# Part of a fused two-layer network's split arithmetic and its last layer norm move to GpSimd, under a reordered step list

## The chip, the cores and the metric

The kernel runs on one core of one Trainium2 chip. A core has a matrix engine (TensorE, in the profile PE, its weight loads PEld), a vector engine (VectorE, DVE), an activation engine (ScalarE, ACT), a general engine (GpSimd, POOL) and an engine that here only issues DMAs (SyncE, SP). They run side by side, each its own instructions in order, and wait for one another by semaphores. The metric is the device time of one execution in microseconds; for the kernel before, the median of three runs.

## The reference

The input is `X`, 8 batches of 512 rows of 128 numbers. Four blocks follow one another, each added to its input and then layer-normed (`post-LN`, no scale or shift):

```
x = ln(x + linear_attention(x))       # 16 heads of 8, running sum of k v^T, causal, then two small matrices
x = ln(x + fp4_ffn(x))                # 128 -> 352 -> 128, silu(gate) * up; inputs and weights rounded to 4-bit blocks of 16
x = ln(x + window_attention(x))       # 16 heads of 8, rotary, softmax over the last 65 positions
x = ln(x + ternary_ffn(x))            # h = silu(x w1) * (x w2), 128 -> 512
                                      # h = gelu(h h1); h = gelu(h h2)   (512 x 512 each);  h w3, 512 -> 128
```

All is float32. The last block's 512 x 512 layers are computed to float32 accuracy with two-part operands: a value is held as a high part, rounded to a format that TensorE takes in one pass, and a low part, the value less its high part.

## The kernel before

A batch is 512 x 128, kept in SBUF as four tiles of 128 rows. Its four blocks are cut into named steps: `a_...` are the linear attention and the 4-bit network of batch j, `b_...` the window attention of batch i, `c_...` and `d_...` the last network and its layer norm, and `f_...` are fills, four matrix products each (L1149) whose result nobody reads. The list `ORDER` (L291) is the body of the program: each entry has a shift, a step name and the step's arguments. Body i runs every entry for the batch i + shift, so three or four batches are in work at a time, and the bodies are written out one after another (`all_bodies`, L368: B + 2 of them; steps of batches that don't exist are left out, and the a-steps of batch 0 stand in a separate list ahead). Every engine walks the same list and issues its own share of each step, so the list sets the order on every engine; an engine that has no share in a step passes over it. The order is written out by hand, there is no planner at run time.

The steps that the change and the prediction touch:

- `a_up` t (DVE, L743) multiplies the gate and up products of tile t. `a_quanth` half, part (DVE, `quantize`, L633 to L646) rounds half of the hidden tile to the 4-bit grid: ten instructions on 128 x 704, six in part 0 and four in part 1. `a_turnh` half (PE, L1003) transposes the rounded half and waits for it; ACT copies the transposes out (L524, L525); `a_down` (PE, L1011) is the down projection; `a_norm2` and `a_normed2` are the layer norm behind it.
- `b_max` t (PE) forms scores of a tile whose row maxima DVE takes (L786); `b_out` half (DVE, L799, L801) divides by the softmax sums; `b_norm` half (PE L1142, then DVE and POOL) is the projection and the layer norm's sums, `b_normed` half (DVE, L701) its last step, which yields `x3`.
- `c_turn` (PE, L885) transposes `x3`; ACT makes the high part (L563), DVE the low part (L812). `c_gate` o, for four blocks of 128 hidden units: six matrix products on PE (L1175 to L1179), the silu on ACT (L571), the product on DVE (L817).
- `c_hidden` n, o, part (called `d_hidden` for some o; the same code) is half of block o of hidden layer n: six matrix products on 128 x 512 (L1194, L1195, L1198), high by high, low weight by high, high weight by low. A hidden part below means these six. Behind part 1 ACT takes the GELU (L590) and, for layer 1, copies it to the high part (L567, semaphore `a_hi`); the low part is the GELU less the high part (L825, function `low`, on DVE), and layer 2's first block (o = 0) waits for the low part of each k (L1197) before it uses it. Block o + 1 of the same layer uses the other of two banks.
- `d_out` k (PE, L1205), `d_norm` (DVE sums, POOL's power) and `d_normed` are the last projection and layer norm. In `d_normed` POOL computes -mean * rstd for four tiles (L438, L440), then ACT writes x * rstd + that (L602, four instructions); SP's `store` waits for it. DVE's `d_norm` of the next batch waits for the store, because it reuses `x_out`.
- In every layer norm POOL adds eps (L431) and takes the power -1/2 (L433) of 128 x 4 or 128 x 2 numbers, between DVE's sums and DVE's last step.

In the stretch from `c_turn` on, DVE's order is: low part of the input, `a_up` 2, product 0, product 1 and low 0, `a_up` 3, product 2 and low 1, product 3 and low 2, low 3 (all of layer 0); `a_quanth` half 0; lows 0 and 1 of layer 1; `a_quanth` half 1; lows 2 and 3 of layer 1; then `a_norm2`. PE's order is gate steps with `a_gate` 2 and 3 between, a fill, hidden parts 1-0-0 to 1-2-0, `a_turnh` 0, a fill, 1-2-1 to 1-3-1, 2-0-0, `a_turnh` 1, 2-0-1, `a_down`.

## Time and profile before

| what | value |
|---|---|
| median of 3 runs | 831.57 us (830.97 to 834.63) |
| the profiled execution | 834.63 us, of which the trace's span is 832.9 us |
| PE busy | 729.0 us, 88% of the span |
| DVE busy | 518.1 us, 62% |
| ACT busy | 360.7 us, 43% |
| POOL busy | 52.2 us, 6% |

The profiled execution is the slowest of the three. Busy time is the union of an engine's instructions; PE's ends are modelled, so a busy PE may still be waiting a little between instructions. In the timeline a row is one instruction or several alike in a row, with its start and length, and in brackets the idle time of the engine ahead of it and the instruction whose semaphore ended that. In the chain of waits the last instruction is followed back through whatever released each step.

### The profile page before, as it was taken

How to read it: one execution, taken by the hardware profiler on the slowest of the kernel's cores; microseconds unless marked ns; L12 is line 12 of the kernel's file. 1: busy time of each engine (PE TensorE's matmuls, PEld its weight loads, DVE VectorE, ACT ScalarE, POOL GpSimd, SP SyncE). 2: the span in 40 equal slices, each digit the busy share in tenths (PEclk: the TensorE clock that was granted, in tenths of full speed). 3: DMA queues.
4: the chain of work that ended last, by engine and by line, in shares of the span. 5: the costliest groups of instructions: out<-in, count | busy, mean ns of one | idle time of the engine just before them, and what ended most of it. 6: DMA issues, size and time to landing. Idle time of an engine off the chain costs nothing.

```text
span 832.9 us, 28218 instructions
## 1 busy us (share of the span) xinstructions
PE 729.0 (88%) x13019; PEld 556.3 (67%) x13019; DVE 518.1 (62%) x1081; ACT 360.7 (43%) x593; POOL 52.2 (6%) x107
## 2 busy tenths in 40 slices
PE   4877778999899998999899998999899998978695
PEld 3754556677757776677667776687667775656575
DVE  5656646856667657856677656955776756844430
ACT  3333233554344533663344543662454444622252
POOL 1010000000110011000100011000100011000100
PEclk9986989999999999999999999999999999989998
DMA  7000000000000000000000000000000000000000
GB/s 231 3 14 1 2 17 4 0 2 3 4 2 26 3 4 3 26 1 4 4 1 26 3 5 2 26 2 4 4 0 26 4 3 3 13 2 2 2 13 14
DMA packets 13494, 10.54 MB, mean 13 GB/s; under 512 B 752, under 2 KB 12096, under 8 KB 13376
## 3 DMA queue, kind: packets, MB, share of 16 engines
q1 hardware_dynamic: 13376, 8.74, 3.5%
q8 instruction: 102, 1.67, 0.9%
q14 instruction: 16, 0.13, 0.1%
HBM read 6.64 MB, written 2.10 MB: 10 GB/s over the span
## 4 chain that ended last, share of the span: by engine, by line
PE 58%; DVE 28%; ACT 5%; issue 3%; POOL 2%; SPq 1%; DMA 1%; DVEq 0%; ACTq 0%; POOLq 0%
PE bank L1194 4%; PE bank L1205 4%; PE bank L1198 3%; PE bank L1195 3%; PE bank L947 3%; PE quad L1052 3%; PE bank L1175 2%; PE bank L1011 2%; DVE shared L643 2%; DVE q_amax L633 2%; PE bank L964 2%; DVE rope_c L799 2%; POOL ln_rs L433 2%; PE quad L1023 2%; PE bank L1132 2%
## 5 line engine op out<-in xcount | busy, mean ns | idle before, releaser
L1194 PE MATMUL bank<-hid_f,hh_T 128*128 128x512 f32 x256 | 109.2, 426 | 0.0
L1195 PE MATMUL bank<-hid_f,hh_T 128*128 128x512 f32 x256 | 100.8, 394 | 0.0
L1198 PE MATMUL bank<-hid_f,hh_T 128*128 128x512 f32 x256 | 100.5, 392 | 0.0
L786 DVE TENSOR_REDUCE max_w<-quad 128x16 f32<-128x1536 f32 x32 | 56.2, 1757 | 42.7 <-PE quad L1065 42.7
L1194 PEld LDWEIGHTS bank<-hid_f,hh_T 128*128 128x128 f32 x256 | 48.4, 189 | 11.9 <-issue 0.2
L1198 PEld LDWEIGHTS bank<-hid_f,hh_T 128*128 128x128 f32 x256 | 48.2, 188 | 11.0
L1195 PEld LDWEIGHTS bank<-hid_f,hh_T 128*128 128x128 f32 x256 | 48.4, 189 | 8.5
L431 POOL TENSOR_TENSOR ln_ve<-ln_mv,eps 128x4 f32<-128x4 f32 (+1 forms) x40 | 8.0, 199 | 734.5 <-DVE ln_mv L692 734.5
L825 DVE TENSOR_TENSOR hid_f<-shared,hid_f 128x512 fp32r<-128x512 f32 x64 | 42.8, 687 | 11.3 <-ACT hid_f L567 10.0
L590 ACT ACTIVATE hid_q<-bank,s_cols 128x512 f32<-128x512 f32 x16 | 11.0, 688 | 79.5 <-PE bank L1198 79.5
L558 ACT ACTIVATE hh_nat<-quad 128x1920 f32<-128x1920 f32 x16 | 28.4, 1772 | 36.2 <-PE quad L1111 36.2
L1088 PE MATMUL quad<-qT_w,shared_w 32*128 32x96 f32 (+2 forms) x1024 | 35.3, 281 | 8.2 <-ACT hh_nat L558 6.9
L567 ACT ACTIVATE hid_f<-shared 128x512 fp32r<-128x512 f32 x64 | 40.2, 628 | 5.2 <-DVE shared L817 4.2
L1088 PEld LDWEIGHTS quad<-qT_w,shared_w 32*128 32x128 f32 x1024 | 31.8, 192 | 15.0 <-ACT hh_nat L558 10.8
L817 DVE SCALAR_TENSOR_TENSOR shared<-bank,s_cols,shared 128x512 f32<-128x512 f32 x32 | 24.0, 751 | 24.0 <-ACT shared L571 16.3
L590 ACT ACTIVATE shared<-bank,s_cols 128x512 f32<-128x512 f32 x32 | 21.9, 686 | 32.4 <-PE bank L1198 32.4
L433 POOL TENSOR_TENSOR ln_rs<-ln_ve,minus_half 128x4 f32<-128x4 f32 (+1 forms) x40 | 35.4, 884 | 3.1
L799 DVE RECIPROCAL rope_c<-bank 128x256 f32<-128x256 f32 x16 | 28.1, 1754 | 10.6 <-PE bank L1132 10.4
L1175 PE MATMUL bank<-xT_f,w_T 128*128 128x512 f32 x64 | 33.1, 518 | 1.5 <-ACT xT_f L563 0.7
L947 PE MATMUL bank<-shared 128*128 128x128 f32 x256 | 32.8, 283 | 0.0
L518 ACT ACTIVATE shared_w<-bank 128x352 f32<-128x352 f32 x28 | 13.0, 464 | 44.4 <-PE bank L993 44.4
L1052 PE MATMUL quad<-shared_w,qT_w 32*32 32x384 f32 (+2 forms) x1024 | 31.5, 481 | 0.0
(223 smaller groups left out, 1658.4 us busy)
## 6 DMA issues: line engine op xcount, KB each, us to landing
...
```

Source lines behind the costliest of these rows:

```text
L433: nc.gpsimd.tensor_tensor(ln_rs[k][:, tiles], ln_ve[:, k, tiles], minus_half[:, tiles], ALU.pow).then_inc(l_rstd[k], 1)
L567: act.activation(hid_f[layer][:, 0, o, :], h_f[:, n % NK, :], ACT.Copy).then_inc(a["hi"], 1)
L786: dve.tensor_reduce(max_w[:, t, :, :], by_head(quad).rearrange("p r m k n -> p r m (k n)"), AX.X, ALU.max, negate=True).then_inc(v["max"], 1)
L799: dve.reciprocal(den, sums[:, L // 2:L]).then_inc(v["rden"], 1)
L825: dve.tensor_tensor(hid_f[layer][:, 1, o, :], h_f[:, o, :], hid_f[layer][:, 0, o, :], ALU.subtract).then_inc(v[f"lo{layer + 1}"], 1)
L947: last = pe.matmul(bank[SCORE_BANK[t % 2]][:, u * P:(u + 1) * P], kx_a[:, c, :, :].rearrange("p m n -> p (m n)"), qx_a[:, c, :, :].rearran ...
L1052: pe.matmul(ps[:, :, first:, :], qT_w[rows, c * C:(c + 1) * C], kx_w[rows, c - WC + first:c + 1, :, :].rearrange("p k m n -> p m k n"), st ...
L1088: pe.matmul(quad[:, r, at[k]:at[k + 1]], kx_w[rows, c, :, :].rearrange("p m n -> p (m n)"), qT_w[rows, c * C:c * C + at[k + 1] - at[k]], s ...
L1175: pe.matmul(ps, w[:, 0, k, :], xT_f[:, 0, :], start=True, stop=False)
L1194: pe.matmul(ps, w[:, 0, k, :], x[:, 0, k, :], start=(k == 0), stop=False)
L1195: pe.matmul(ps, w[:, 1, k, :], x[:, 0, k, :], start=False, stop=False)
L1198: last = pe.matmul(ps, w[:, 0, k, :], x[:, 1, k, :], start=False, stop=(k == NK - 1))
```

## The change

- Layer 1's low part (`low` with layer 1, four subtractions of 128 x 512 per batch) goes from DVE to POOL, into a new POOL step `c_hidden`; PE waits for it on a new semaphore `g_lo`. Layer 0's stays on DVE.
- `d_normed` goes to POOL altogether: two instructions on 128 x 512, (x - mean) and then the product with rstd, both with the second operand broadcast along the row. ACT's four instructions and POOL's two small ones go, with the tiles `minus_one` and `ln_bias`.
- `ORDER` is another list. It is cut at another place (its bodies start at hidden part 1-3-1, so B + 1 of them do), and steps are moved against one another: `f_quad` 1 and 2 stand behind `a_gate` 1, ahead of `c_turn`; `f_ffn` 1 stands ahead of `b_norm` 0; `a_gate` 3 stands behind `c_gate` 2 and `a_up` 3 behind `c_gate` 3; `a_turnh` 0 stands behind hidden part 1-3-0 and `a_turnh` 1 behind 2-0-1; the `d_hidden` parts and `d_out` stand earlier, `a_values` 0 ahead of `b_max` 2. The entries are otherwise the same 91.

```diff
@@ -138,8 +138,6 @@
         ln_mv = [sb(f"ln_mv{k}", [P, NT, 2]) for k in range(4)]
         ln_ve = sb("ln_ve", [P, 4, NT])
         minus_half = sb("minus_half", [P, NT])
-        minus_one = sb("minus_one", [P, NT])
-        ln_bias = sb("ln_bias", [P, NT])
         eps = sb("eps", [P, NT])
         ln_go = sb("ln_go", [P, 1])
         ln_rs = [sb(f"ln_rs{k}", [P, NT]) for k in range(4)]
@@ -226,9 +224,9 @@
             "xTw", "vxa", "vxw", "qTw", "kxw", "maxT", "exp", "xTf", "silu_f", "gelu1", "gelu2", "hi")}
 
         v = {n: sem("v_" + n) for n in (
-            "sta", "sca", "qx", "hid4", "qh", "rope", "kxw", "max", "split", "rden", "yw", "xlo", "h0", "lo1", "lo2")}
-        g_negated = sem("g_negated")
-        g_bias = sem("g_bias")
+            "sta", "sca", "qx", "hid4", "qh", "rope", "kxw", "max", "split", "rden", "yw", "xlo", "h0", "lo")}
+        g_centred = sem("g_centred")
+        g_lo = sem("g_lo")
         vx_zero = sem("vx_zero")
         l_step = [sem(f"l_step{k}") for k in range(4)]
         l_var = [sem(f"l_var{k}") for k in range(4)]
@@ -289,24 +287,23 @@
 
 
         ORDER = [
-            (0, "a_turnq"), (-1, "b_normed", 0), (-1, "b_out", 1), (0, "a_gate", 0), (-1, "f_quad", 0), (0, "a_up", 0),
-            (-1, "b_norm", 1), (-1, "f_ffn", 1), (0, "a_gate", 1), (-1, "b_normed", 1), (0, "a_up", 1), (-1, "c_turn"),
-            (0, "a_gate", 2), (0, "a_up", 2), (-1, "c_gate", 0), (0, "a_gate", 3), (-1, "c_gate", 1), (0, "a_up", 3),
-            (-1, "c_gate", 2), (-1, "c_gate", 3), (-1, "f_quad", 1), (-1, "c_hidden", 1, 0, 0), (0, "a_quanth", 0, 0),
-            (-1, "c_hidden", 1, 0, 1), (0, "a_quanth", 0, 1), (-2, "d_normed"), (-1, "c_hidden", 1, 1, 0),
-            (-1, "c_hidden", 1, 1, 1), (-1, "c_hidden", 1, 2, 0), (0, "a_turnh", 0), (0, "a_quanth", 1, 0),
-            (-1, "f_quad", 2), (0, "a_quanth", 1, 1), (-1, "c_hidden", 1, 2, 1), (-1, "c_hidden", 1, 3, 0),
-            (-1, "c_hidden", 1, 3, 1), (-1, "c_hidden", 2, 0, 0), (0, "a_turnh", 1), (-1, "c_hidden", 2, 0, 1),
-            (0, "a_down"), (1, "a_turn"), (-1, "c_hidden", 2, 1, 0), (1, "a_proj", 0), (-1, "c_hidden", 2, 1, 1),
-            (0, "a_norm2"), (0, "b_turn"), (1, "a_proj", 1), (0, "a_normed2"), (0, "b_proj"), (0, "b_values", 0),
-            (-1, "d_hidden", 2, 2, 0), (0, "b_values", 1), (1, "a_scores", 0), (1, "a_scores", 1), (0, "b_turnqk"),
-            (1, "a_scores", 2), (1, "a_scores", 3), (0, "b_max", 0), (1, "a_state", 0), (-1, "d_hidden", 2, 2, 1),
-            (0, "b_max", 1), (1, "a_state", 1), (-1, "d_hidden", 2, 3, 0), (0, "b_max", 2), (1, "a_values", 0),
-            (-1, "d_hidden", 2, 3, 1), (1, "a_values", 1), (0, "b_max", 3), (0, "b_split"), (-1, "d_out", 0),
-            (-1, "d_out", 1), (1, "a_y", 0), (1, "a_y", 1), (-1, "d_out", 2), (-1, "d_out", 3), (-1, "d_norm"),
-            (1, "a_y", 2), (1, "a_y", 3), (0, "b_turnm"), (1, "a_norm"), (0, "b_score", 0), (0, "f_ffn", 0),
-            (0, "b_score", 1), (0, "b_weigh", 0), (0, "b_score", 2), (1, "a_normed"), (0, "b_weigh", 1), (1, "a_quant"),
-            (0, "b_out", 0), (0, "b_norm", 0), (0, "b_weigh", 2),
+            (-1, "c_hidden", 1, 3, 1), (0, "a_quanth", 1, 0), (-1, "c_hidden", 2, 0, 0), (-1, "c_hidden", 2, 0, 1),
+            (0, "a_quanth", 1, 1), (0, "a_turnh", 1), (-1, "c_hidden", 2, 1, 0), (0, "a_down"), (-1, "c_hidden", 2, 1, 1),
+            (1, "a_turn"), (-1, "d_hidden", 2, 2, 0), (-1, "d_hidden", 2, 2, 1), (1, "a_proj", 0), (0, "b_turn"),
+            (1, "a_proj", 1), (0, "a_norm2"), (0, "a_normed2"), (0, "b_proj"), (0, "b_values", 0),
+            (-1, "d_hidden", 2, 3, 0), (0, "b_values", 1), (1, "a_scores", 0), (1, "a_scores", 1), (0, "b_turnqk"),
+            (1, "a_scores", 2), (1, "a_scores", 3), (0, "b_max", 0), (1, "a_state", 0), (-1, "d_hidden", 2, 3, 1),
+            (0, "b_max", 1), (1, "a_state", 1), (-1, "d_out", 0), (1, "a_values", 0), (0, "b_max", 2), (1, "a_values", 1),
+            (-1, "d_out", 1), (0, "b_max", 3), (1, "a_y", 0), (1, "a_y", 1), (-1, "d_out", 2), (0, "b_split"),
+            (-1, "d_out", 3), (1, "a_y", 2), (1, "a_y", 3), (0, "b_turnm"), (-1, "d_norm"), (1, "a_norm"), (1, "a_normed"),
+            (0, "b_score", 0), (0, "f_ffn", 0), (0, "b_score", 1), (0, "b_weigh", 0), (0, "b_score", 2), (1, "a_quant"),
+            (0, "b_weigh", 1), (0, "b_out", 0), (0, "f_ffn", 1), (0, "b_norm", 0), (0, "b_weigh", 2), (0, "b_normed", 0),
+            (0, "b_out", 1), (1, "a_turnq"), (1, "a_gate", 0), (0, "f_quad", 0), (1, "a_up", 0), (0, "b_norm", 1),
+            (1, "a_gate", 1), (0, "f_quad", 1), (0, "f_quad", 2), (0, "b_normed", 1), (1, "a_up", 1), (0, "c_turn"),
+            (1, "a_gate", 2), (0, "c_gate", 0), (1, "a_up", 2), (0, "c_gate", 1), (0, "c_gate", 2), (1, "a_gate", 3),
+            (0, "c_gate", 3), (1, "a_up", 3), (0, "c_hidden", 1, 0, 0), (0, "c_hidden", 1, 0, 1), (0, "c_hidden", 1, 1, 0),
+            (-1, "d_normed"), (0, "c_hidden", 1, 1, 1), (0, "c_hidden", 1, 2, 0), (0, "c_hidden", 1, 2, 1),
+            (0, "c_hidden", 1, 3, 0), (1, "a_quanth", 0, 0), (1, "a_quanth", 0, 1), (1, "a_turnh", 0),
         ]
 
         FILL = 4
@@ -366,7 +363,7 @@
                     steps[name](idx, *which)
 
         def all_bodies(steps):
-            for i in range(B + 2):
+            for i in range(B + 1):
                 body(steps, i)
 
         def since(eng, s, count):
@@ -421,7 +418,6 @@
             nc.gpsimd.memset(f4_nat[:, :], 0.0).then_inc(zeroed, 1)
             nc.gpsimd.memset(minus_half[:, :], -0.5)
             nc.gpsimd.memset(eps[:, :], EPS)
-            nc.gpsimd.memset(minus_one[:, :], -1.0)
             nc.gpsimd.memset(max_hl[:], 0.0).then_inc(zeroed, 1)
 
             def rstd(i, k, part=0):
@@ -432,12 +428,20 @@
                 pool.wait_ge(l_var[k], n + 1)
                 nc.gpsimd.tensor_tensor(ln_rs[k][:, tiles], ln_ve[:, k, tiles], minus_half[:, tiles], ALU.pow).then_inc(l_rstd[k], 1)
 
+            def c_hidden(i, n, o, part):
+                if n == 1 and part == 1:
+                    pool.wait_ge(a["hi"], 2 * NK * i + NK + o + 1)
+                    nc.gpsimd.tensor_tensor(hid_f[1][:, 1, o, :], h_f[:, o, :], hid_f[1][:, 0, o, :],
+                                            ALU.subtract).then_inc(g_lo, 1)
+
             def d_normed(i):
 
                 pool.wait_ge(l_rstd[3], i + 1)
-                nc.gpsimd.tensor_tensor(ln_bias[:, :], ln_mv[3][:, :, 0], minus_one[:, :], ALU.mult).then_inc(g_negated, 1)
-                pool.wait_ge(g_negated, i + 1)
-                nc.gpsimd.tensor_tensor(ln_bias[:, :], ln_bias[:, :], ln_rs[3][:, :], ALU.mult).then_inc(g_bias, 1)
+                nc.gpsimd.tensor_tensor(x_out[:, :, :], ln_r[3][:, :, :], ln_mv[3][:, :, 0:1].to_broadcast([P, NT, P]),
+                                        ALU.subtract).then_inc(g_centred, 1)
+                pool.wait_ge(g_centred, i + 1)
+                nc.gpsimd.tensor_tensor(x_out[:, :, :], x_out[:, :, :], ln_rs[3][:, :].unsqueeze(2).to_broadcast([P, NT, P]),
+                                        ALU.mult).then_inc(l_step[3], 1)
 
             def a_weights(j, g):
                 if g == HH_TURNED - 1:
@@ -445,7 +449,7 @@
                     nc.gpsimd.memset(vx_w[:, :, :], 0.0).then_inc(vx_zero, 1)
 
             STEPS = {"a_weights": a_weights, "a_norm": lambda j: rstd(j, 0), "b_norm": lambda i, half: rstd(i, 2, half), "a_norm2": lambda j: rstd(j, 1),
-                     "d_norm": lambda i: rstd(i, 3), "d_normed": d_normed}
+                     "d_norm": lambda i: rstd(i, 3), "d_normed": d_normed, "c_hidden": c_hidden}
             pool.wait_ge(zeroed, 2)
             pool.wait_ge(wq_step, 10)
             nc.gpsimd.memset(vx_a[:, :, :], 0.0).then_inc(vx_zero, 1)
@@ -584,7 +588,7 @@
                         act.activation(act_warm[:, :], ident[:, 0:1], ACT.Gelu)
                     return
                 if n == 1:
-                    act.wait_ge(v["lo1"], NK * i + o + 1)
+                    act.wait_ge(v["lo"], NK * i + o + 1)
                 act.wait_ge(p[f"h{n}"], NK * i + o + 1)
                 dst = h_f[:, o, :] if n == 1 else hid2_f[o]
                 act.activation(dst, bank[HIDDEN_BANK[o % 2]][:, :], ACT.Gelu,
@@ -596,14 +600,7 @@
             def a_weights(j, g):
                 turn_copies(g, g + 1)
 
-            def d_normed(i):
-                act.wait_ge(g_bias, i + 1)
-                for t in range(NT):
-                    last = act.activation(x_out[:, t, :], ln_r[3][:, t, :], ACT.Identity, bias=ln_bias[:, t:t + 1],
-                                          scale=ln_rs[3][:, t:t + 1])
-                last.then_inc(l_step[3], 1)
-
-            STEPS = {"d_normed": d_normed, "a_weights": a_weights, "a_turn": a_turn, "a_proj": a_proj, "a_values": a_values, "a_y": a_y, "a_turnq": a_turnq, "a_gate": a_gate, "a_turnh": a_turnh,
+            STEPS = {"a_weights": a_weights, "a_turn": a_turn, "a_proj": a_proj, "a_values": a_values, "a_y": a_y, "a_turnq": a_turnq, "a_gate": a_gate, "a_turnh": a_turnh,
                      "b_turn": b_turn, "b_values": b_values, "b_turnqk": b_turnqk, "b_split": b_split, "b_turnm": b_turnm,
                      "b_score": b_score, "c_turn": c_turn, "c_gate": c_gate, "c_hidden": c_hidden, "d_hidden": c_hidden}
             prologue(STEPS)
@@ -819,19 +816,14 @@
                 if o >= 1:
                     low(i, o - 1)
 
-            def low(i, o, layer=0):
-
-                dve.wait_ge(a["hi"], 2 * NK * i + NK * layer + o + 1)
-                dve.tensor_tensor(hid_f[layer][:, 1, o, :], h_f[:, o, :], hid_f[layer][:, 0, o, :],
-                                  ALU.subtract).then_inc(v[f"lo{layer + 1}"], 1)
+            def low(i, o):
+
+                dve.wait_ge(a["hi"], 2 * NK * i + o + 1)
+                dve.tensor_tensor(hid_f[0][:, 1, o, :], h_f[:, o, :], hid_f[0][:, 0, o, :], ALU.subtract).then_inc(v["lo"], 1)
 
             def c_hidden(i, n, o, part):
-                if part == 1:
-                    return
-                if n == 1:
-                    low(i, (o - 1) % NK, layer=int(o > 0))
-                elif o == 0:
-                    low(i, NK - 1, layer=1)
+                if n == 1 and o == 0 and part == 0:
+                    low(i, NK - 1)
 
             def d_norm(i):
                 dve.wait_ge(p["zf"], i + 1)
@@ -1194,7 +1186,7 @@
                     pe.matmul(ps, w[:, 0, k, :], x[:, 0, k, :], start=(k == 0), stop=False)
                     pe.matmul(ps, w[:, 1, k, :], x[:, 0, k, :], start=False, stop=False)
                     if o == 0:
-                        pe.wait_ge(v[f"lo{n}"], NK * i + k + 1)
+                        pe.wait_ge(v["lo"] if n == 1 else g_lo, NK * i + k + 1)
                     last = pe.matmul(ps, w[:, 0, k, :], x[:, 1, k, :], start=False, stop=(k == NK - 1))
                 if part == 1:
                     last.then_inc(p[f"h{n}"], 1)
```

## Rows read from the trace of the kernel before

**Rows 1.** The page, parts 1 and 4: busy time; the chain by engine.

```profile
PE 729.0 (88%) x13019; PEld 556.3 (67%) x13019; DVE 518.1 (62%) x1081; ACT 360.7 (43%) x593; POOL 52.2 (6%) x107
...
PE 58%; DVE 28%; ACT 5%; issue 3%; POOL 2%; SPq 1%; DMA 1%; DVEq 0%; ACTq 0%; POOLq 0%
```

**Rows 2.** Windows: stretch, length, busy us (instructions) by engine, clock, DMA.

```profile
367.90:460.80 92.90, 85.74 (x1617) 66.37 (x1616) 62.03 (x131) 44.00 (x74) 5.84 (x12) 1.00 0.03 8
...
748.60:752.00 3.40, 3.40 (x57) 2.08 (x58) 1.34 (x1) 0.00 (x0) 0.00 (x0) 0.51 0.00 0
```

**Rows 3.** Waits of PE over the span: total us, times, longest us.

```profile
PE bank L1142 <- DVE yT_w L801: 12.0, 9, 2.4
PE bank L1003 <- DVE hid_q L646: 11.4, 14, 1.0
PE bank L885 <- DVE x L701: 9.5, 8, 2.2
```

**Rows 4.** Timeline of PE, 422.7 to 452: start, us, instruction, [idle before].

```profile
422.77 0.65 PE L885 MATMUL bank<-cst,x 128*128 128x128 f32 x4 [1.04 <-DVE x L701]
...
432.20 1.04 PE L1149 MATMUL quad<-ident_bf 128*128 128x512 bf16 x4
...
432.89 0.59 PE L1194 MATMUL bank<-hid_f,hh_T 128*128 128x512 f32 x1
...
441.12 0.87 PE L1003 MATMUL bank<-cst,hid_q 128*128 128x128 f32 x6 [1.01 <-DVE hid_q L646]
...
441.83 1.03 PE L1149 MATMUL quad<-ident_bf 128*128 128x512 bf16 x4
...
448.98 0.88 PE L1003 MATMUL bank<-cst,hid_q 128*128 128x128 f32 x6 [0.63 <-DVE hid_q L646]
...
451.07 1.16 PE L1011 MATMUL bank<-down_T,shared_w 128*128 128x128 f32 x9
```

**Rows 5.** Timeline of DVE, 400 to 450.

```profile
400.76 0.69 DVE L684 TENSOR_TENSOR ln_a<-bank,x_in 128x512 f32<-128x512 f32 x1 [2.27 <-PE bank L972]
...
434.46 0.88 DVE L633 TENSOR_REDUCE q_amax<-shared_w 128x44 f32<-128x704 f32 x1
...
436.06 0.89 DVE L636 TENSOR_TENSOR hh_nat<-shared_w,q_inv 128x704 f32<-128x704 f32 x1
...
441.10 1.29 DVE L825 TENSOR_TENSOR hid_f<-shared,hid_f 128x512 fp32r<-128x512 f32 x2
```

**Rows 6.** The page, part 5: costly groups, busy us, mean ns of one.

```profile
L825 DVE TENSOR_TENSOR hid_f<-shared,hid_f 128x512 fp32r<-128x512 f32 x64 | 42.8, 687 | 11.3 <-ACT hid_f L567 10.0
...
L590 ACT ACTIVATE shared<-bank,s_cols 128x512 f32<-128x512 f32 x32 | 21.9, 686 | 32.4 <-PE bank L1198 32.4
...
L567 ACT ACTIVATE hid_f<-shared 128x512 fp32r<-128x512 f32 x64 | 40.2, 628 | 5.2 <-DVE shared L817 4.2
```

**Rows 7.** POOL's groups by form: busy us, mean ns of one.

```profile
L433 POOL TENSOR_TENSOR ln_rs<-ln_ve,minus_half 128x4 f32<-128x4 f32 x24 | 24.2, 1008 | 1.9
...
L431 POOL TENSOR_TENSOR ln_ve<-ln_mv,eps 128x4 f32<-128x4 f32 x24 | 4.8, 201 | 604.9 <-DVE ln_mv L692 604.9
L431 POOL TENSOR_TENSOR ln_ve<-ln_mv,eps 128x2 f32<-128x2 f32 x16 | 3.2, 197 | 129.6 <-DVE ln_mv L692 129.6
...
L425 POOL MEMSET max_hl<- 128x512 bf16 x1 | 0.5, 525 | 0.0
```

**Rows 8.** Timeline, DVE and POOL: L440 beside L701, and alone.

```profile
422.11 0.60 DVE L701 TENSOR_SCALAR x<-ln_w,ln_mv,ln_rs 128x128 f32<-128x128 f32 x2 [1.16 <-POOL ln_rs L433]
...
422.25 0.26 POOL L440 TENSOR_TENSOR ln_bias<-ln_bias,ln_rs 128x4 f32<-128x4 f32 x1
...
828.26 0.20 POOL L440 TENSOR_TENSOR ln_bias<-ln_bias,ln_rs 128x4 f32<-128x4 f32 x1
```

**Rows 9.** Timeline of ACT at the end.

```profile
828.49 1.65 ACT L602 ACTIVATE x_out<-x_out,ln_bias,ln_rs 128x128 f32<-128x128 f32 x4 [6.86 <-POOL ln_bias L440]
```

**Rows 10.** Timeline of PE in the last batch: a long wait.

```profile
748.54 0.18 PE L1045 MATMUL quad<-ident_bf 128*128 128x32 bf16 x1 [3.04 <-ACT shared_w L545]
```

## The prediction

> **What bounds the kernel now.** I read the page's busy shares first, then the chain that ended last, then the windows of one batch each, then PE's waits, then the timeline of PE and DVE around the biggest waits. The busy shares say that PE is the engine with most to do, 88% [rows 1]; the chain of waits says that this is not all, because 28% of it runs through DVE [rows 1]. The reader should then see that the kernel is a steady pipeline: the stretch from one batch's `b_proj` to the next lasts 92.9 us, with PE busy for 85.7 and the clock at 1.00 [rows 2]. So some 7 us per batch are PE's idle time, and another few are filler matmuls (L1149). The waits name the idle time: `b_norm` (L1142) on DVE's `yT_w`, the transposes `a_turnh` (L1003) on `hid_q`, `c_turn` (L885) on `x3` [rows 3].
>
> Two stretches matter. From `a_norm`'s result (DVE starts on it at 400.76) to `c_turn` at 422.77, 22 us, DVE's chain sets the time and PE has idle time in it (1.04 us at `c_turn` alone) [rows 4, 5]. From `c_turn` to `a_down` at 451.07, 28.3 us, PE works through the gate steps and the first hidden layer, waits 1.01 and 0.63 us for the two quantized halves, and spends two fills there: 0.69 us from 432.20 to 432.89, and as much behind 441.83 [rows 4].
>
> **The change, part by part, for one batch of the steady pipeline.** The terms up to the shared-port one are as if POOL and DVE did not disturb each other.
>
> *The order alone.* Read from the diff, the new list is the old one cut at another place, with some steps moved. Two fills (`f_quad` 1 and 2) go from the hidden stretch to the stretch ahead of `c_turn`, and `f_ffn` 1 to the wait ahead of `b_norm` 0. Both receiving places hold idle time (12.0 us over eight batches at L1142, 1.5 each; 9.5 at L885, 1.2 each [rows 3]), so they cost nothing there; with that cover gone each would cost 0.69.
>
> Now the hidden stretch with `c_turn` at time 0. The gate steps have the same instructions in both orders (`a_gate` 3 one place later), so I keep their 9.4 us (432.20 less 422.77), and DVE still starts on the first half at 11.7 (434.46) [rows 4, 5]. A half takes 6.6 us on DVE (from 434.46 to 441.10, where the next instruction starts), so half 0 is ready at 18.3 [rows 5]. PE now does seven hidden parts before `a_turnh` 0 instead of five and a fill. Five parts take 7.2 us to their modelled end (432.89 to 441.12 less 1.01), 1.4 each without the drain [rows 4]; PE arrives at 9.4 + 9.8 = 19.2 and the 1.01 us wait is gone. Next is half 1: the two low-part subtractions that stood between the halves (1.29 us at 441.10 [rows 5]) have left DVE, so it is ready at 18.3 + 6.6 = 24.9. PE has 0.7 (441.12 to 441.83) + 3 x 1.4 = 4.9 us of work until then, so it arrives at 24.1 and waits 0.8: that is what is late next. `a_turnh` 1 ends at 25.7 with hidden part 2-0-1 already done; in the old order PE had done the same at 28.3. Gain 2.6 us.
>
> Later, `a_values` 0 and `b_max` 3 have less hidden work in front of them while DVE reduces the scores. Each can wait for one DVE instruction, or for nothing: between no loss and 0.6 us; I take 0.1, since the hidden parts that now stand together also save a few switches. Gain of the order, with DVE relieved: 2.5 us per batch.
>
> *The low part on POOL.* Four 128x512 subtractions per batch; no row has such an instruction on POOL. Bounds: the memset of 512 columns, 0.53 us, below; above, the power's 1.01 us for four columns, which would be 129 us for 512. Nearest is the two-input add, 197 ns at two columns and 201 at four, so 2 ns per column: 0.2 + 1.0 = 1.2 us, my value [rows 7]. Who waits is PE in part 2-0-1: GELU and the copy of the high part take 0.69 + 0.63 [rows 6] after part 1-3-1 ends at 21.3, so the subtraction runs from 22.8 to 24.0, and PE needs it at about 23.8. That 0.2 is covered by the wait until 24.9. The queue counts too: six instructions in order from 13.8 on must end by about 24.6, 1.8 us each; beyond that the cover is gone, and each further tenth costs six. Behind the waiting subtraction on POOL stand the last layer norm's two instructions, the next subtractions and then `a_norm2`'s power, which is not due before `a_down` has ended.
>
> *The last layer norm on POOL.* ACT loses four instructions, 1.65 us [rows 9], which stood between two GELUs and cost PE nothing; POOL loses two four-column products and gains two of 128x512, 2.4 us. The store waits for them and DVE's next `d_norm` for the store, half a batch later: nothing. At the very end 2.4 us replace 0.2 [rows 8], 1.65 [rows 9] and a first product like L440: 0.3 us more. SP's queue keeps its order of loads and stores.
>
> *POOL beside DVE.* Here lies the sign. The subtractions and the layer norm now run inside the two halves. The only rows with a POOL instruction of two SBUF inputs beside a DVE instruction that reads SBUF are L440's: it takes 0.26 us beside the pair of L701 (it starts at 422.25, the pair runs from 422.11 for 0.60), and 0.20 at 828.26, where DVE stands still [rows 8]. By the slope above its four columns are 0.008 us of data; it lost 0.06. That is a wait, not a shared rate. How long a wait for 512 columns is, no row shows: between none and the whole of the other's instruction, on whichever comes second. I take the whole, with 1.1 us held by each POOL instruction (1.2 less part of its fixed 0.2), and keep 0.53 (the memset) as the low end.
>
> The Trainium skill's page "SBUF — State Buffer", section "Who interferes with whom", says that a DVE instruction with two SBUF inputs contends with a GpSimd instruction that reads SBUF, and that the first one holds the shared port for its whole instruction. By that rule the sum is the one that follows; if instead nothing were held, it is the first rival. The trace agrees so far as L440's 0.06 us go.
>
> From the second product on (436.06 less 434.46, 1.6 us into a half [rows 5]) four of a half's seven instructions have two SBUF inputs (L636, L643, L644, L646), and the other three are of L701's kind, beside which L440 waited. First subtraction ready at 13.8: it waits for L636 (to 14.1), holds DVE for 1.1, and from there the two engines alternate, because each time one ends the other is waiting: subtraction 0, the two of the layer norm, subtractions 1 and 2 all fall into half 0, which ends at 18.3 + 5 x 1.1 - 0.3 = 23.5. PE, there at 19.2, waits 4.3 us. Subtraction 3 falls into half 1: 23.5 + 6.6 + 1.1 = 31.2 instead of 24.9. The price is 6.3 us, the balance per batch +3.8.
>
> **Sum.** Seven batches have a hidden stretch beside the next batch's halves; in the first of them there is no layer norm yet, so its price is 4 x 1.1 - 0.3 = 4.1 and its balance +1.6. The last batch has no halves: two fills go into idle time (-1.4), its last subtraction takes 1.2 instead of 0.69 [rows 6] (+0.5), and the end is 0.3 longer: -0.6. In all 6 x 3.8 + 1.6 - 0.6 = +24 us on the profiled execution's 834.63 (span 832.9): 858.5. That execution is 3.1 above the median of 831.57, so **855** against the median. By the same sum 0.9 held gives 847 and 1.2 held 859.
>
> **The rivals.**
> *Nothing is held.* Then the seven batches gain 2.5 each and the last 0.6: -18, so 813. For it: four columns are the only sample, and DVE's pair shows no gap beside them. Against it: the 0.06 us.
> *Held in part.* With 0.53 us held the price is 2.9, the balance +0.4 (-0.7 in the first batch): 833, no change. At about 0.5 us held per POOL instruction faster turns into slower; for a part speaks that L440 ended at 422.51, ahead of the pair's end at 422.71 [rows 8].
> *Held, and the clock falls too.* PE's idle time of 3.04 us until 748.54 [rows 10] was followed by 3.4 us at 0.51 of the clock [rows 2], 1.2 GHz instead of 2.4. A wait of 4.3 us per batch may do the same; behind `a_turnh` 0 the wait for half 1 hides it, behind `a_turnh` 1 it would cost 1.7 us per batch, 12 in all: 867.
> *It does not do what it says.* PE waits for the low parts instead of the halves, and DVE's relief is worth nothing. That needs 2.2 us for each POOL instruction: 13.8 + 6 x 2.2 = 27.0 is 2.4 behind 24.6, against the gain of 2.5, so about 831.
>
> **Chances.** Forecast (845 to 862) 0.47; clock as well or longer holds (862 to 875) 0.07; held in part or slow POOL (823 to 845) 0.14, of which 0.10 within half a per cent; nothing held (808 to 823) 0.32. About half a per cent, 4 us, is what a measurement tells from no change: faster 0.33, same 0.10, slower 0.57. The range 811 to 866 leaves out half of the clock's case and a third of the fastest; the forecast's own range is 845 to 862.
>
> **What would show it.** In the new profile: L1149's fills ahead of `c_turn` with the idle time at `c_turn` shorter; POOL's subtraction near 1.2 us where DVE stands still (the last batch) and longer beside DVE; L636 to L646 stretched, or preceded by idle time without a semaphore's name; PE's waits at L1003 for `hid_q` of about 4 us and 3 us. If instead a half still takes 6.6 us and L1003 waits less than 1 us, the shared-port step is wrong and the time is near 813. If PE's longest waits stand at L1198 on POOL, the POOL duration is wrong.

## The result, and the profile after

The changed kernel takes 868.94 us in the median of four runs (861.54 to 872.34), against 832.54 for the kernel before on the same chip: 1.0423 times as long, 95% interval 1.0343 to 1.0504. The direction was forecast, the size was not: 855 was said, with 866 as the upper end. Lines that matter have moved: `a_turnh` is L995 (was L1003), `c_turn` L877 (L885), `b_norm` L1134 (L1142), the quantize instructions L630 to L643 (L633 to L646), POOL's subtraction L434.

The changed kernel's page, parts 1 and 4, which answer to [rows 1]:

```profile
PE 743.3 (86%) x13019; PEld 564.6 (65%) x13019; DVE 532.3 (61%) x1049; ACT 348.3 (40%) x561; POOL 118.9 (14%) x138
...
PE 56%; DVE 28%; ACT 6%; issue 4%; POOL 2%; SPq 1%; DMA 1%; POOLq 0%; DVEq 0%; ACTq 0%
```

DVE has 32 instructions less than before and yet 14 us more busy time: its instructions have grown longer. PE's waits over the span in the changed kernel (total us, times, longest), which answer to [rows 3]:

```profile
PE bank L995 <- DVE hid_q L643: 28.8, 14, 3.5
...
PE bank L1134 <- DVE yT_w L798: 5.1, 6, 2.4
...
PE bank L951 <- issue: 4.4, 4, 1.5
PE quad L1064 <- issue: 3.7, 2, 2.0
...
PE bank L1190 <- POOL hid_f L434: 3.1, 6, 0.9
...
PE bank L877 <- DVE x L698: 1.3, 8, 0.2
```

The reader should see three things. The wait for the quantized halves has gone from 11.4 to 28.8 us. The waits at `b_norm` and `c_turn` have shrunk from 12.0 to 5.1 and from 9.5 to 1.3, since the fills now stand there. And two rows name nothing but "issue": PE stood idle and no wait that the profile shows held it.

DVE's timeline in one half 0 of the changed kernel (start, us, instruction), to be laid beside [rows 5]:

```profile
549.84 0.89 DVE L633 TENSOR_TENSOR hh_nat<-shared_w,q_inv 128x704 f32<-128x704 f32 x1
550.77 1.50 DVE L635 TENSOR_SCALAR hh_nat<-hh_nat 128x704 int32<-128x704 int32 x1
552.30 1.25 DVE L636 TENSOR_SCALAR hh_nat<-hh_nat 128x704 f32<-128x704 f32 x1
553.59 1.61 DVE L640 SCALAR_TENSOR_TENSOR shared<-hh_nat 128x704 f32<-128x704 f32 x1
555.23 1.85 DVE L641 TENSOR_TENSOR hh_nat<-shared,hh_nat 128x704 f32<-128x704 f32 x1
557.12 1.13 DVE L642 TENSOR_SCALAR q_sc<-q_sc 128x44 f32<-128x44 f32 x1
558.28 0.89 DVE L643 TENSOR_TENSOR hid_q<-hh_nat,q_sc 128x704 f32<-128x704 f32 x1
```

POOL's timeline beside it, and one subtraction of the last batch, where DVE stands still:

```profile
550.45 1.43 POOL L434 TENSOR_TENSOR hid_f<-shared,hid_f 128x512 fp32r<-128x512 f32 x1 [14.97 <-ACT hid_f L571]
551.85 1.32 POOL L440 TENSOR_TENSOR x_out<-x_out,ln_mv 128x512 f32<-128x512 f32 x1
553.25 1.21 POOL L443 TENSOR_TENSOR x_out<-x_out,ln_rs 128x512 f32<-128x512 f32 x1
554.41 3.79 POOL L434 TENSOR_TENSOR hid_f<-shared,hid_f 128x512 fp32r<-128x512 f32 x2
...
844.48 1.28 POOL L434 TENSOR_TENSOR hid_f<-shared,hid_f 128x512 fp32r<-128x512 f32 x1 [1.44 <-ACT hid_f L571]
```

Five POOL instructions run without a pause, and five DVE instructions in a row are longer by 0.97, 0.72, 0.72, 0.96 and 0.94 us than the 0.53, 0.53, 0.89, 0.89 and 0.19 which the same instructions take in the kernel before. L642 has 44 elements in a row, so 0.94 us cannot be a shared rate; it stood and waited. L633 was running when the first subtraction came, and L643 starts when POOL has ended: both keep their 0.89 us. POOL waits in its turn: the two subtractions in the row of 3.79 us take 1.9 each, against 1.28 alone.

### The profile page after: what moved, and what is told of

Read it like the earlier page. It is cut to its first block, busy times and chain, and to the rows that moved or that the text cites. A ratio compares the mean times of both kernels' runs of the same rounds, so it can differ in the third digit from the quotient of the medians.

```text
span 866.4 us, 28185 instructions
## 1 busy us (share of the span) xinstructions
PE 743.3 (86%) x13019; PEld 564.6 (65%) x13019; DVE 532.3 (61%) x1049; ACT 348.3 (40%) x561; POOL 118.9 (14%) x138
## 3 DMA queue, kind: packets, MB, share of 16 engines
q8 instruction: 102, 1.67, 0.8%
## 4 chain that ended last, share of the span: by engine, by line
PE 56%; DVE 28%; ACT 6%; issue 4%; POOL 2%; SPq 1%; DMA 1%; POOLq 0%; DVEq 0%; ACTq 0%
PE bank L1186 3%; PE bank L939 3%; PE bank L1190 3%; PE quad L1044 3%; PE bank L1187 3%; DVE hh_nat L641 3%; PE quad L1080 3%; PE bank L1197 3%; PE bank L1124 2%; DVE shared L640 2%; PE bank L1003 2%; PE bank L1167 2%; DVE hid_q L643 2%; PE bank L956 2%; DVE max_w L783 2%
## 5 line engine op out<-in xcount | busy, mean ns | idle before, releaser
L1186 PE MATMUL bank<-hid_f,hh_T 128*128 128x512 f32 x256 | 109.2, 427 | 0.6
L1190 PE MATMUL bank<-hid_f,hh_T 128*128 128x512 f32 x256 | 104.8, 409 | 3.1 <-POOL hid_f L434 3.1
L1187 PE MATMUL bank<-hid_f,hh_T 128*128 128x512 f32 x256 | 104.1, 406 | 0.0
L434 POOL TENSOR_TENSOR hid_f<-shared,hid_f 128x512 fp32r<-128x512 f32 x32 | 51.5, 1616 | 163.5 <-ACT hid_f L571 163.5
L1190 PEld LDWEIGHTS bank<-hid_f,hh_T 128*128 128x128 f32 x256 | 50.6, 198 | 17.8 <-POOL hid_f L434 5.6
L1186 PEld LDWEIGHTS bank<-hid_f,hh_T 128*128 128x128 f32 x256 | 50.7, 198 | 13.5 <-ACT shared L575 3.9
L1187 PEld LDWEIGHTS bank<-hid_f,hh_T 128*128 128x128 f32 x256 | 50.7, 198 | 9.3
L814 DVE SCALAR_TENSOR_TENSOR shared<-bank,s_cols,shared 128x512 f32<-128x512 f32 x32 | 24.0, 751 | 30.1 <-ACT shared L575 20.5
L508 ACT ACTIVATE shared<-bank 32x512 f32<-32x512 f32 x32 | 18.8, 588 | 49.3 <-PE bank L884 48.8
L995 PE MATMUL bank<-cst,hid_q 128*128 128x128 f32 (+1 forms) x84 | 13.6, 303 | 28.8 <-DVE hid_q L643 28.8
L1044 PE MATMUL quad<-shared_w,qT_w 32*32 32x384 f32 (+2 forms) x1024 | 33.6, 492 | 0.0
L594 ACT ACTIVATE hid_own<-bank,s_cols 128x512 f32<-128x512 f32 x16 | 11.0, 688 | 56.3 <-PE bank L1190 56.3
```

Source lines behind the costliest of these rows:

```text
L434: nc.gpsimd.tensor_tensor(hid_f[1][:, 1, o, :], h_f[:, o, :], hid_f[1][:, 0, o, :], ALU.subtract).then_inc(g_lo, 1)
L594: act.activation(dst, bank[HIDDEN_BANK[o % 2]][:, :], ACT.Gelu, scale=s_cols[:, 1 + n, o:o + 1]).then_inc(a[f"gelu{n}"], 1)
L1044: pe.matmul(ps[:, :, first:, :], qT_w[rows, c * C:(c + 1) * C], kx_w[rows, c - WC + first:c + 1, :, :].rearrange("p k m n -> p m k n"), st ...
L1186: pe.matmul(ps, w[:, 0, k, :], x[:, 0, k, :], start=(k == 0), stop=False)
L1187: pe.matmul(ps, w[:, 1, k, :], x[:, 0, k, :], start=False, stop=False)
L1190: last = pe.matmul(ps, w[:, 0, k, :], x[:, 1, k, :], start=False, stop=(k == NK - 1))
```

## The experiments

Four theories stand in the expectations. **A**: POOL and DVE shut each other out for whole instructions, in turns, and that is the price. **B**: the new order costs it, and POOL harms nobody. On the stretch from `b_max` 0 to `a_norm`, which gave back less than forecast: **C**, it runs short of instructions when its long matmuls are taken away; **D**, VectorE and ScalarE pace it. All ratios are against the kernel before on the same chip, with a 95% interval.

**1. The engines alone** (label e1_engines_only).

```
  ORDER and B + 2 bodies: as in the kernel before
  subtraction of layer 1's low part, last norm: on GpSimd, as changed
```

> The engines of the change (subtraction of layer 1's low parts and the last norm on GpSimd) in the order of the kernel before, fills where they were. Theory A (GpSimd and VectorE shut each other out for whole instructions, alternating, and the five GpSimd instructions of a batch fall on the quantization of a_quanth): four or five quantize instructions of each batch stretched by about 1.0 to 1.2 us, the other way round 1.3 us of subtraction gone between the two halves: 3.5 to 5 us a batch on the path, 858 to 872 us. Rival B (the new order is what costs, GpSimd harms nobody): quantize instructions at 527 and 892 ns, and 825 to 835 us.

Measured: 869.24 us, ratio 1.0377 [1.0329, 1.0424]. In the old order, with the fills where they were, the two moves to POOL cost about as much as the whole change does. DVE's timeline in a half 0 of this kernel:

```profile
350.08 1.66 DVE L637 TENSOR_SCALAR hh_nat<-hh_nat 128x704 f32<-128x704 f32 x1
351.78 1.62 DVE L641 SCALAR_TENSOR_TENSOR shared<-hh_nat 128x704 f32<-128x704 f32 x1
353.43 1.61 DVE L642 TENSOR_TENSOR hh_nat<-shared,hh_nat 128x704 f32<-128x704 f32 x1
355.07 1.13 DVE L643 TENSOR_SCALAR q_sc<-q_sc 128x44 f32<-128x44 f32 x1
```

Four instructions are stretched by 0.72 to 1.13 us, 3.5 in all, and `a_turnh` 0 comes 21.85 us behind `c_turn` instead of 18.35. Theory B falls.

**2. POOL only writes** (e2_write_only).

```
- nc.gpsimd.tensor_tensor(hid_f[1][:, 1, o, :], h_f[...], hid_f[1][:, 0, ...], ALU.subtract)
+ nc.gpsimd.memset(hid_f[1][:, 1, o, :].bitcast(F32), 0.0)
  last norm: on ScalarE, as before
```

> The order of the change, VectorE relieved as in the change, but GpSimd only writes: a memset of layer 1's low part stands in place of the subtraction (so the low part of layer 1 is left out of the sums), and the last norm is back on ScalarE. Theory A: quantize instructions back at 527 and 892 ns, the waits of both a_turnh for hid_q under 1 us each, 5 to 6 us a batch less than the changed kernel: 818 to 828 us if the order itself loses the time between b_max 0 and a_norm, 806 to 814 us if that loss was GpSimd's too. Rival B (the order costs): 855 us or more.

Measured: 828.42 us, ratio 0.9919 [0.9883, 0.9955]. This kernel leaves layer 1's low part out of the sums. DVE beside a memset, first a `tensor_scalar`, then an instruction of two inputs:

```profile
340.27 0.57 DVE L643 TENSOR_SCALAR hh_nat<-hh_nat 128x704 int32<-128x704 int32 x1
...
349.01 0.90 DVE L649 TENSOR_TENSOR hh_nat<-shared,hh_nat 128x704 f32<-128x704 f32 x1
```

The memsets on POOL's timeline at these places:

```profile
339.93 0.53 POOL L438 MEMSET hid_f<- 128x512 f32 x1 [14.97 <-ACT hid_f L572]
...
348.99 0.53 POOL L438 MEMSET hid_f<- 128x512 f32 x1 [2.79 <-ACT hid_f L572]
```

PE's wait for the halves in this kernel, over the span:

```profile
PE bank L1003 <- DVE hid_q L651: 6.3, 7, 1.0
```

The same order, the same relief for DVE, an instruction on POOL at the same place. L649, of two inputs, runs beside a memset for half a microsecond and takes 0.90 us: for such instructions it is POOL's reading that shuts DVE out. A `tensor_scalar` is not safe from a memset: L643, with 0.19 us of a memset still to run, takes 0.04 longer, in all seven batches. The time is just above the range given for a loss that is the order's own (818 to 828): with next to nothing held the order gains 8 us between the medians, not the 18 of my first rival (813).

**3. The last norm back on ScalarE** (e3_norm_back).

```
  subtractions: on GpSimd;  d_normed: four activations on ScalarE, as before
```

> The changed kernel with the last norm back on ScalarE, the four subtractions still on GpSimd. Theory A: two of the five instructions that hold VectorE in half 0 are gone, 1.0 to 1.2 us each: c_turn to the first a_turnh from 23.0 to 20.7 us, 2.0 to 2.4 us a batch, 850 to 855 us. Rival B (the order): 866 to 872 us, no change.

Measured: 852.91 us, ratio 1.0219 [1.0152, 1.0286]; `a_turnh` 0 comes 20.5 us behind `c_turn` (after: 23.0). Two holds less are worth about 17 us by the two ratios. DVE's timeline in this kernel, the end of one half 0 left out:

```profile
350.61 1.51 DVE L644 TENSOR_SCALAR hh_nat<-hh_nat 128x704 int32<-128x704 int32 x1
...
355.71 0.89 DVE L639 TENSOR_REDUCE q_amax<-shared_w 128x44 f32<-128x704 f32 x1
...
357.11 0.43 DVE L641 RECIPROCAL q_inv<-q_sc 128x44 f32<-128x44 f32 x1
357.57 1.46 DVE L642 TENSOR_TENSOR hh_nat<-shared_w,q_inv 128x704 f32<-128x704 f32 x1
```

POOL beside the last three:

```profile
355.74 2.54 POOL L438 TENSOR_TENSOR hid_f<-shared,hid_f 128x512 fp32r<-128x512 f32 x2 [3.00 <-ACT hid_f L573]
```

The reduction and the reciprocal run through beside a subtraction in their usual 0.89 and 0.43 us, and the two subtractions take 1.27 each as if alone. The product behind them (L642) is held again. Not every DVE instruction is exposed.

**4. The parts where they were** (e4_parts_before). The change takes two hidden parts (2-2-1 and 2-3-0) out of the stretch from `b_max` 0 on and puts them ahead of it, behind `a_turnh` 1; here they go back. With them the `d_out` steps go back, which the change had set apart one by one, and `a_values` 0.

```
- ... a_turnh 1, 2-1-0, a_down, 2-1-1, a_turn, 2-2-0, 2-2-1, a_proj 0 ...
+ ... a_turnh 1, a_down, a_turn, 2-1-0, a_proj 0, 2-1-1 ... b_max 0, 2-2-1, b_max 1, 2-3-0, b_max 2, 2-3-1 ...
```

> The changed kernel with the parts of layer 2 and d_out behind a_down where the kernel before has them (one part more behind a_down, two more beside b_max). Theory C (the stretch from b_max 0 to a_norm loses its 1.8 us a batch because the change takes the long matmuls out of it, so that TensorE runs short of work between short instructions): the stretches behind a_down take what they took before, 64.6 us from a_down to the next c_turn, 1.8 to 2 us a batch less, 853 to 857 us. Rival D (the stretch is paced by VectorE and ScalarE, or only runs late, wherever the parts stand): 866 to 872 us.

Measured: 861.04 us, ratio 1.0266 [1.0213, 1.0319]: 8 us less than the changed kernel between the medians, 13 by the two ratios, and between the two ranges given. From `a_turnh` 1 to `a_norm` a batch takes 43.0 us in the mean of five, against 44.15. Two things ate a part of the gain. `a_down` now waits 0.31 us in each batch for ScalarE. And in two of the batches the granted clock (TensorE's, as a share of 2.4 GHz) was 0.92 and 0.93 in the stretch behind `a_down`, which then took 21.3 and 21.2 us instead of 19.7. It comes behind the long wait of `a_turnh` 0, so the test is cleaner without that wait:

**5. The same in a kernel without the long wait** (e5_write_only_parts): experiment 2 with the parts of experiment 4.

> The kernel in which GpSimd only writes the low part of layer 1 (which is left out of the sums) and ScalarE does the last norm, with the parts of layer 2 and d_out behind a_down where the kernel before has them; no long wait for hid_q and so no fall of the clock is left in it. Theory C (the stretch from b_max 0 to a_norm runs out of instructions once its long matmuls are taken away): that stretch back from 20.6 to 21.7 us with two parts more in it, TensorE's idle time that ends in no wait down from 14.5 us to about 9 in all, 1.2 to 1.4 us a batch less: 817 to 821 us. Rival D (VectorE and ScalarE pace it): 826 to 830 us, as without the move.

Measured: 822.4 us, ratio 0.984 [0.9779, 0.9901], 1.4 us above theory C's range and 3.6 below theory D's. The stretch from `b_max` 0 to `a_norm`, one batch each: length, then busy us and instructions of PE, PEld, DVE, ACT, POOL, and the clock. The kernel before:

```profile
470.60:491.70 21.10, 20.73 (x765) 16.23 (x763) 12.37 (x23) 5.87 (x10) 0.20 (x1) 1.00 0.02 5
```

The changed kernel:

```profile
589.90:610.90 21.00, 19.18 (x752) 14.60 (x750) 12.36 (x23) 5.11 (x9) 0.36 (x2) 1.00 0.02 5
```

Experiment 2:

```profile
466.60:487.50 20.90, 18.62 (x753) 14.63 (x751) 12.43 (x23) 5.11 (x9) 0.62 (x2) 1.00 0.02 5
```

Experiment 5:

```profile
462.60:483.70 21.10, 20.71 (x764) 16.20 (x762) 12.37 (x23) 5.85 (x10) 0.20 (x1) 1.00 0.02 5
```

These are the rows to read twice. With two long parts more in it, 1.55 us of busy time for PE (before against after) or 2.1 (experiment 5 against 2), the stretch takes 0.1 or 0.2 us more. Where the parts stand, PE is busy nearly throughout; where they don't, it idles. The rows of the kernel before and of experiment 5 are the shortest of five batches, though: the means are 21.6 us before, 20.8 after, 21.0 in experiment 2 and 21.6 in experiment 5. So two hidden parts, 1.37 us each, cost 0.6 to 0.8 us there, and taking them out gave back no more. In these means PE's idle time in stretches of over 0.15 us goes from 0.4 us a batch before to 1.7 after; another 0.9 us lies in `d_out`, `a_y`, `b_max` and `a_values` steps that take longer without such idle time. Since experiments 4 and 5 put `d_out` and `a_values` 0 back as well, no run tells their share of that from the parts'.

The expectation for theory D was drawn carelessly: a stretch that VectorE paces would take the parts for nothing too, and so the time does not tell C from D. What PE idles for does. Of the 2.3 us of idle time in experiment 2's row, two stretches of 1.40 and 0.29 us end in no wait, 0.25 us in a wait for ScalarE, and none of over 0.05 us in one for VectorE. Over the whole trace, from 60 us on and counting stretches of over 0.15 us, PE's idle time that ends in no wait is 8.0 us before, 15.2 after, 14.5 in experiment 2 and 8.6 in experiment 5.

**6. All code half a fetch further** (e8_shift), to see whether the instruction fetch is the supply that runs short.

```
  a_fill(j, 0), ahead of the first batch:
+     for _ in range(64): pe.matmul(bank[C0][:, 0:P], ident_bf, ident_bf)
```

> The changed kernel with 64 more short matmuls ahead of the first batch, 128 instructions of TensorE and so half of one 16 KB instruction fetch: all later code stands half a fetch further on, the work of the batches is the same. Theory C with the instruction fetch as its cause: TensorE's idle time in the dense stretches that ends in no wait is again 13 to 17 us, but stands before other lines and in other batches, and each such idle ends 2.2 to 3.0 us after a fetch begins. Rival D (VectorE, ScalarE or the chain of data): the same lines in the same batches as in the changed kernel. Time 868 to 876 us by both.

Measured: 867.41 us in one run, 0.6 below its range. The idle stretches without a wait add up to 12.9 us, a little under the range given, and most stand elsewhere. Worked out from the records of the two traces, those over 0.3 us in the four batches from 280 us on (start of the instruction that ends it, its line, length, and how long before that the last fetch of PE's instructions began):

```
changed kernel                         shifted by 128 instructions
312.6 us L951  1.49  2.7 us            306.8 us L884  1.62  2.9 us
330.1    L1124 1.05  2.7               405.1    L1197 1.10  2.7
412.2    L951  0.47  2.4               506.9    L956  1.32  2.4
415.6    L1064 1.73  2.4               524.3    L1124 0.59  2.4
503.7    L884  1.10  2.3               601.4    L884  1.15  2.3
605.8    L951  1.37  2.6               609.3    L951  0.35  2.3
622.8    L1124 0.54  2.3
```

The page's DMA part shows that queue as 102 transfers of 1.67 MB in all, 16 KB each; by their records they start 3.3 us apart at the closest. All 12 idle stretches over 0.15 us of the changed kernel end 2.3 to 2.9 us after a fetch began, and all 17 of the shifted one 2.2 to 2.9. L951 and L956 stand in `a_y`, L884 in `a_values`, L1064 in `b_turnm`, L1124 in `b_weigh`, L1197 in `d_out`. In the batch that began at 341.5 us the 1.73 us before L1064 are gone and 1.10 before L1197 have come. In these stretches fetches are mostly 3.3 to 4.5 us apart, and less than a fifth of the time lies so far behind one, so idle time that had nothing to do with them would end at other distances too. I take it that arriving code ends it, and that theory D falls as the cause of this idle time; how the 2.2 us come about, of which the transfer itself takes 0.9 to 1.5, stays open.

The Trainium skill's page "Runtime: NRT & Kernel Launch", section "Instruction fetch mechanics", says that each engine's code comes in 16 KiB blocks of 256 instructions over a queue of its own, and that crossing a block is mostly hidden. On the blocks the traces agree (102 x 256 instructions are PE's 26,038 and a few). On "mostly hidden" they agree too, with 102 fetches against 9 to 17 such idle stretches in a trace; but those add up to the measured 8 to 15 us.

**7. Which reading on POOL** (e12_copy): experiment 3 with a copy of one input.

```
- nc.gpsimd.tensor_tensor(low, h_f, high, ALU.subtract)
+ nc.gpsimd.tensor_copy(low, h_f)
```

This kernel leaves layer 1's low part wrong.

> The kernel with the subtractions on GpSimd and the last norm on ScalarE, but with a copy of one input (h_f) in place of the subtraction of two; the low part of layer 1 is so left wrong. If every GpSimd instruction that reads SBUF shuts VectorE out, the quantize instructions beside it are stretched as beside the subtraction, by the copy's own time, and the time is 840 to 852 us. If only those with two inputs do, quantize instructions stay at 527 and 892 ns and the time is that with the write alone, 826 to 830 us.

Measured: 833.74 us, ratio 0.9982 [0.9946, 1.0019], under the one range and above the other. POOL's first two copies of a batch:

```profile
434.77 0.77 POOL L438 CAST hid_f<-shared 128x512 fp32r<-128x512 f32 x1 [14.98 <-ACT hid_f L572]
...
439.52 0.62 POOL L438 CAST hid_f<-shared 128x512 fp32r<-128x512 f32 x1 [2.98 <-ACT hid_f L572]
```

DVE's instructions beside the first copy and two later ones:

```profile
435.10 0.81 DVE L643 TENSOR_SCALAR hh_nat<-hh_nat 128x704 int32<-128x704 int32 x1
...
441.11 1.00 DVE L641 TENSOR_TENSOR hh_nat<-shared_w,q_inv 128x704 f32<-128x704 f32 x1
...
444.19 1.23 DVE L649 TENSOR_TENSOR hh_nat<-shared,hh_nat 128x704 f32<-128x704 f32 x1
```

A copy holds DVE too, but it takes 0.61 us and holds 0.1 to 0.34 of it: 0.7 us a batch in all, and `a_turnh` 1 comes 26.1 us behind `c_turn` against 25.4 with the memset. So a reader of one input excludes as well; being shorter, it holds for less. The records of the changed kernel and of experiments 1, 2, 3 and 7 give one measure for all: where a two-input instruction of DVE or a `tensor_scalar` starts beside a subtraction, a product or a copy that POOL is running, or a `tensor_scalar` beside a memset, it is longer by what POOL's instruction has left to run, less 0.14 or 0.15 us, in each of 123 cases.

**8. What the order gives without POOL** (e10_fills_only, e6_early_scale, e7_early_fills). The trace of before says that DVE's chain sets both `a_turnh`. Then moving fills is worth nothing by itself, and DVE's idle 1.84 us behind `c_gate` 0 is worth something.

```
e10:  f_quad 1 and 2 ahead of c_turn, in the kernel before
e6:   a_quanth 0, instructions 1 to 3 behind c_gate 0, in the kernel before
e7:   e10, and instruction 1 ahead of c_turn, 2 to 4 behind c_gate 0
```

> The kernel before with fills 1 and 2 moved ahead of c_turn and nothing else, VectorE's work unchanged. If VectorE's chain sets both a_turnh, as read in the trace of before, taking 1.74 us of TensorE's work out of the way gains nothing: 828 to 834 us, the waits for hid_q 1.7 us a batch longer. If TensorE set them: 818 to 824 us.

> The kernel before, with one edit: the first three of the ten quantize instructions of half 0 (879, 186 and 428 ns) run on VectorE behind c_gate 0, where it idles 1.84 us, in place of behind c_gate 3. If VectorE's chain from c_turn to the first a_turnh is the bound there, as read in the trace of before, both a_turnh come 1.5 us earlier, up to TensorE's waits of 1.0 and 0.6 us: 1.5 us a batch, 818 to 822 us. If c_gate 1's product comes late by it and TensorE waits at c_gate 2: 828 to 834 us.

> The kernel before, with the half of the change's order that needs no GpSimd (fills 1 and 2 ahead of c_turn) and a relief of VectorE that needs none either: the first quantize instruction of half 0 ahead of c_turn's low part (0.94 us idle there), the next three behind c_gate 0 (1.5 us in 1.84 idle). VectorE's chain is 2.4 us shorter, and TensorE, without 1.74 us of fills, is there in time: 2.0 to 2.5 us a batch, 812 to 818 us, the granted clock as before. If the fills no longer fit into the wait for c_turn's x: 820 to 826 us.

Measured: 834.11 us, ratio 0.9983 [0.9959, 1.0008], at the top of its range, for the fills; 821.19, ratio 0.9826 [0.9762, 0.9889], for the three early instructions; 818.62, ratio 0.9796 [0.9735, 0.9856], for both, 0.6 us above its range. The fills alone only lengthen PE's wait for `hid_q`:

```profile
PE bank L1001 <- DVE hid_q L644: 22.6, 14, 1.8
```

The same wait in the kernel with both:

```profile
PE bank L1008 <- DVE hid_q L639: 8.7, 7, 1.3
```

With DVE's chain shorter, `a_turnh` 0 comes at 16.4 us instead of 18.35. The fills are not quite free any more: `a_norm` to `c_turn` takes 23.8 us instead of 23.3.

**9. The rest of that wait** (e9_early_half, e11_lows_late).

> As the kernel with early quantize instructions and early fills, and the other two of the first six as well: the scale's two small ones behind a_up 2, the two next (0.89 and 0.53 us) behind c_gate 0, the sixth (0.53 us) behind c_gate 2, where VectorE still idles 0.58, 1.86 and 0.46 us. VectorE's chain is another 1.05 us shorter, and TensorE's wait ahead of the second a_turnh (1.25 us in each batch) is to shrink by that: 808 to 813 us. If the products of c_gate come late by it and TensorE waits there instead: 817 to 822 us.

Measured: 820.42 us, ratio 0.985 [0.9793, 0.9908], no more than e7: in the second range, but not for the reason given with it. DVE, now ahead, waits between the halves for what the low part reads:

```profile
435.65 0.69 DVE L830 TENSOR_TENSOR hid_f<-shared,hid_f 128x512 fp32r<-128x512 f32 x1 [1.29 <-ACT hid_f L565]
```

So the next kernel takes the subtractions out of DVE's way, not onto POOL but behind half 1:

```
- DVE: ... half 0, low 0, low 1, half 1 ...    PE: ... 2-0-0, a_turnh 1 ...
+ DVE: ... half 0, half 1, low 0, low 1 ...    PE: ... a_turnh 1, 2-0-0 ...
```

> As the kernel with the whole first part of half 0 early, and the two subtractions of layer 1's low parts 0 and 1, which stand on VectorE between the halves and wait there for ScalarE's copies, moved behind half 1; the first part of layer 2 (1.37 us of TensorE), which reads them, moves behind the second a_turnh. Half 1 then starts right behind half 0: the second a_turnh about 2.5 us earlier after c_turn, 1.37 of it given back behind it: 1.1 us a batch less, 809 to 813 us. If TensorE waits for the late low parts behind the second a_turnh: 817 to 822 us, no change.

Measured: 811.16 us, ratio 0.9724 [0.9643, 0.9805], with all work done. `a_turnh` 1 comes 21.4 us behind `c_turn` (before: 26.2), and PE waits for the halves less than 0.1 us a batch. It beats both kernels, and its relief for DVE is the one that the change sought, had from the order alone.

## Why the prediction was wrong in size and right in direction

By the starts of the steps in the traces, means of five batches (those that began between 236 and 635 us), in us; "forecast" is the prediction's own sum:

```
stretch                 before  forecast  after   exp. 2  exp. 5
c_turn to a_turnh 0      18.35     23.5   23.0     19.5    19.5
a_turnh 0 to a_turnh 1    7.86      7.7    7.7      5.8     5.8
a_turnh 1 to a_norm      43.3      42.0   44.15    44.1    42.5
a_norm to next c_turn    23.3      23.3   23.7     23.8    23.3
```

**POOL beside DVE** held as told, and a little cheaper: the five in half 0 and the one in half 1 came where they were put, at 4.3 and 1.06 us of stretch where 5.2 and 1.1 had been forecast (L643 in half 1 takes 1.95 beside the fourth subtraction). PE's waits for a half were 3.5 us at most in these batches, not 4.3. So the direction was right for the reason given.

**The subtraction's length** was 1.28 us alone for 1.2; each of the norm's products 1.04 for 1.2. PE did wait for POOL (L1190), 3.1 us in all, where nothing had been put; the wait for half 1, which follows, covers it.

**The order up to `a_turnh` 1** gains what was said within half a microsecond: with nothing held `a_turnh` 1 starts 25.4 us behind `c_turn`, forecast 24.9.

**The step that failed** is the sentence on the later stretch: "Each can wait for one DVE instruction, or for nothing: between no loss and 0.6 us; I take 0.1". It measures 2.25, of which 0.3 is one batch at a low clock, below; in experiment 2, which has none there, it is 2.2. From `a_turnh` 1 to `a_norm` the new order has one part of 1.37 us less to do, so 42.0 had been expected (43.3 less 1.37, plus 0.1); it takes 44.15. Putting the parts back without any hold (experiment 5 against 2) returns 1.6 of that.

Nor was the mechanism the one named: no wait of PE for DVE of over 0.15 us stands in the stretch from `b_max` 0 to `a_norm` of these batches. What stands there is idle time without a wait, 1.2 us a batch more than before, which goes with the fetches of code (experiment 6), and 0.9 us of longer steps, whose cause stays open (experiment 5). The row that could have said so was at hand: PE had "issue" idle time in the trace of before as well, and a stretch of 765 matmuls in 21 us is of another kind than one of 70 in 18. I priced hidden parts by PE's time, and that stretch is short of something else as well: at 256 instructions in 3.3 us, the closest two fetches come, the 1,502 matmuls and weight loads left in it would take 19.4 us, more than the 19.0 that my terms leave it. That is an estimate from these rows; no run shows that fetches cannot come closer.

**The clock** did fall, a rival with 0.07 chance. Half 0's wait and what follows it, windows of the changed kernel:

```profile
536.20:559.20 23.00, 19.30 (x78) 13.76 (x78) 17.91 (x22) 11.91 (x19) 7.68 (x5) 1.00 0.08 24
559.20:569.00 9.80, 8.98 (x37) 7.02 (x38) 7.33 (x10) 4.08 (x11) 1.29 (x1) 0.83 0.00 0
```

PE idles 3.7 us of the first, and the second has a granted clock of 0.83, a mean of time at 1.2 and at 2.4 GHz. As the rival said, the wait for half 1 hides that: the same stretch takes 9.7 us in experiment 3, at 1.00. In the first two batches the clock fell later, behind `a_turnh` 1, and the cost came out about as the rival has it: 3.1 us from `a_turnh` 1 to `a_down` at 0.64, against 2.1 at 1.00, and 0.6 more to `b_max` 0 at 0.97, 1.6 us in each of two batches where the rival put 1.7 in all seven. So the measured 868.94 is near the rival's 867 by luck: the clock gave 3.2 of its 12 us. One batch has a clock of 0.93 ahead of `c_turn` and loses 1.6 us, but experiment 2, without the long wait, has the same (0.87, 2.3 us), so this happens without the long wait; what brings it on is not shown.

Summed over the profiled execution, the span grew by 33.5 us (866.4 against 832.9) where 24 had been forecast. The late stretch gives 13.8 more than forecast over six batches, 3.2 of it by the clock, and the stretch to `c_turn` 2.0 more, the cheaper holds 3.0 less, and the last two batches with the start 2.6 less, a sum of 10.2; the 0.7 us between that and 9.5 I put down to the rounding of the forecast's terms.
